# Second attention layer, end of a batch: reciprocals of twelve heads early, four heads' sums in a compact tile, bias joined to the split

## What was changed

Heads 0 to 11 keep one row each in a tile of 12x512 (`s_early`), which DVE inverts in four pieces of 12x128 (`inverse(0..3)`). Heads 12 to 15 have their sums laid out four rows of 128 a head, in a tile of 16x128 (`s_last`), which one reciprocal inverts (`inverse_last`). B0 to B2 use the early tile, B3 the compact one, with four matmuls of 16x128 and a second 0/1 matrix. In the device loop the B's stand between nV2, nV3 and nV4; in the last batch B0 to B2 stand in steps 17 to 19 of the last group and B3 after two of the four transposes. ACT adds the bias while it makes the hi part, straight from `oa`, and DVE's lo part adds the bias and subtracts hi in one instruction; both now go by feature tile k, and O0 waits for all four. The semaphore `v_biased` goes.

```diff
-    out += [] if last else [f"nV{t}" for t in range(TT + 1)]
-    return out + [f"B{k}" for k in range(KT)] + [f"O{t}" for t in range(TT)]
+    out += [f"B{k}" ...] if last else ["nV0", "nV1", "B0", "nV2", "B1", "nV3", "B2", "B3", "nV4"]
+    return out + [f"O{t}" for t in range(TT)]
...
 # SP
+                        if h < EARLY:
+                            sp.dma_start(s_early[h:h + 1, :], row)...
+                        else:
+                            sp.dma_start(s_last[(h - EARLY) * TT:(h - EARLY + 1) * TT, :], row as 4 x 128)...
 # ACT
+                    def as_hi_(k):
+                        if k == 0: wait pv_step BSTEP
+                        wait pb_free of B{k}
+                        act.activation(AS[0][:, :, k, :], oa[:, k, :], ACT.Identity, bias=par("v_b1", k))
+                    not last: hi nV0, hi nV1, o_out(15), as_hi_(0), hi nV2, as_hi_(1), hi nV3, as_hi_(2), as_hi_(3), hi nV4
+                    last:     o_out(15), as_hi_(0..2), turned_mlp 0, 1, as_hi_(3), turned_mlp 2, 3
 # DVE
+                        dve.reciprocal(s_early[:, q * P:(q + 1) * P])      # inverse(q)
+                        dve.reciprocal(s_last)                             # inverse_last, after the sums of all heads
+                        dve.scalar_tensor_tensor(AS[1][:, :, k, :], oa[:, k, :], bias, AS[0][:, :, k, :], add, subtract)
+                    not last: o_sum(14), inverse(0), inverse(1), lo nV0, inverse(2), inverse(3), lo nV1, o_sum(15),
+                              scaled(0), as_lo_(0), lo nV2, scaled(1), as_lo_(1), lo nV3, inverse_last,
+                              scaled(2), as_lo_(2), scaled(3), as_lo_(3), lo nV4, adds of O0 to O3
+                    last:     steps 12 to 15: inverse(0..3); steps 17 to 19: scaled(0..2); then o_sum(14), o_sum(15),
+                              as_lo_(0..2), inverse_last, turned_mlp 0, scaled(3), turned_mlp 1, as_lo_(3), turned_mlp 2, 3
 # PE
+                        B{k}: wait result n-2 read; k == 0: wait four inverses; k == 3: wait five
+                    not last: ..., values(78), values(79), B0, nV2, B1, nV3, B2, B3, nV4, O0 to O3
+                    last:     steps 17 to 19: B0, B1, B2 behind values; then turn_mlp 0, 1, B3, turn_mlp 2, 3, O0 to O3
 # start of the kernel, DVE
-            link(dve.tensor_copy(pick, 16 rows of ident, 16x512))
+            dve.tensor_copy(pick, 12 rows, 12x512)
+            link(dve.tensor_copy(pick_last, 16 rows, 16x512))
```

More of the change, by code:

```diff
@@ L79 @@
 OPEN_NORM = 4
+EARLY = H - HG
 LAG = 4
@@ L108, in results @@
         out += [u for _, _, u in sorted(fillers(c, last) + turn)]
-    out += [] if last else [f"nV{t}" for t in range(TT + 1)]
-    return out + [f"B{k}" for k in range(KT)] + [f"O{t}" for t in range(TT)]
+    out += [f"B{k}" for k in range(KT)] if last else ["nV0", "nV1", "B0", "nV2", "B1", "nV3", "B2", "B3", "nV4"]
+    return out + [f"O{t}" for t in range(TT)]
 FIRST = ([f"nT{k}" for k in range(KT)] + ["nC", "nQ0", "nK0", "nKC0", "nQ1", "nK1", "nKC1"]
@@ L339, in program @@
         r_ready = sem("r_ready")
-        v_biased = sem("v_biased")
         as_hi = sem("as_hi")
@@ L1132, in batch @@
                         hi(b, "nV1")
[L1133 to L1136, removed]
-                    else:
-                        for u in range(4):
+                        o_out(H - 1)
+                        as_hi_(0)
+                        hi(b, "nV2")
+                        as_hi_(1)
+                        hi(b, "nV3")
+                        as_hi_(2)
+                        as_hi_(3)
+                        hi(b, "nV4")
+                    else:
+                        o_out(H - 1)
+                        for k in range(KT - 1):
+                            as_hi_(k)
+                        for u in range(2):
                             turned_mlp(LAYERS[1], 0, u, 2 + u % 2)
[L1140 to L1147, removed]
+                        as_hi_(KT - 1)
+                        for u in range(2, 4):
+                            turned_mlp(LAYERS[1], 0, u, 2 + u % 2)
                 for u in split_by_act(FIRST):
@@ L1569, in batch @@
                     o_sum(H - 2)
[L1571 to L1574, removed]
                     if not last:
+                        inverse(0)
+                        inverse(1)
                         lo(b, "nV0")
+                        inverse(2)
+                        inverse(3)
                         lo(b, "nV1")
-                    o_sum(H - 1)
@@ L1579, in batch @@
-                    if not last:
-                        lo(b, "nV2")
-                    else:
[L1582 to L1585, removed]
+                        o_sum(H - 1)
+                        for k in range(2):
+                            scaled(k)
+                            as_lo_(k)
+                            lo(b, f"nV{k + 2}")
+                        inverse_last()
@@ new lines, in batch @@
+                        for k in range(2, KT):
+                            scaled(k)
+                            as_lo_(k)
+                        lo(b, "nV4")
+                    else:
+                        o_sum(H - 1)
+                        for k in range(KT - 1):
+                            as_lo_(k)
+                        inverse_last()
+                        turned_mlp(LAYERS[1], 0, 0, 2)
+                        scaled(KT - 1)
+                        turned_mlp(LAYERS[1], 0, 1, 3)
+                        as_lo_(KT - 1)
@@ L1595, in batch @@
[L1595 to L1604, removed]
+                    for t in range(TT):
+                        n = use1(f"O{t}", last)
+                        dve.wait_ge(pb_full, at(0, b, USES, n + 1))
+                        dve.wait_ge(xres_biased, at(0, b, TT, t + 1))
+                        dve.tensor_tensor(tok[:, t, :], bank[n % 2][:, :], tok[:, t, :], ALU.add).then_inc(pb_free, 1)
@@ L1995, in batch @@
                                 project(b, u, part, n, last)
+                            if not ahead and i >= 17:
+                                spread_inverse(i - 17)
                             if ahead and i == TURN:
```

93 lines of the change are left out of this document (70 added, 23 removed).

## What the kernel has to compute

```
h    = concat([ctx, x])                            # 512 context rows + 64 latents
q    = x @ q_w + q_b;   k, v = h @ kv_w + kv_b     # 64 latents are keys too
attn = softmax(mask(q k^T / 32))                   # per head, over 576 keys
o    = attn @ v                                    # 16 heads x 32
x    = x + o @ out_w + out_b                       # then rmsnorm, gelu MLP
```

## Baseline

| | us |
|---|---|
| runs (3), median | 1831.68 (1827.63 to 1835.1) |
| profiled execution, its own time | 1841.25 |
| span of the profile | 1839.4 |
| PE busy | 1642.5 (89%) |
| DVE / ACT / POOL busy | 1010.6 / 700.5 / 542.0 |

### Profiler output for the unedited kernel

The page is one execution under the profiler, slowest core; times in us unless marked ns, Lnnn a source line. Parts: engine busy times, 40 slices in busy tenths (PEclk is TensorE's granted clock), DMA queues, the critical chain, the costliest instruction groups (busy, mean ns, idle before and its releaser), DMA issues.

```text
span 1839.4 us, 23103 instructions
## 1 busy us (share of the span) xinstructions
PE 1642.5 (89%) x6993; PEld 1228.5 (67%) x6993; DVE 1010.6 (55%) x1612; ACT 700.5 (38%) x1260; POOL 542.0 (29%) x543
## 2 busy tenths in 40 slices
PE   5778887899999998889988999899987789999998
PEld 4667775667878886556655666666643567787886
DVE  4665565654343335577757856784877364334333
ACT  3433333431111111367557746673776232111111
POOL 2232245404040414134423423351366310404000
PEclk9788898999999998799989999898986799999999
DMA  5012023501010224323222323222221500101011
GB/s 179 1 41 64 23 86 104 182 1 46 0 46 0 80 83 150 94 82 108 79 70 90 104 62 102 84 94 71 84 71 41 206 30 0 46 1 45 0 45 46
DMA packets 60731, 126.13 MB, mean 69 GB/s; under 512 B 10398, under 2 KB 10723, under 8 KB 60643
## 3 DMA queue, kind: packets, MB, share of 16 engines
q1 hardware_dynamic: 53602, 102.08, 17.1%
q0 software_dynamic: 7040, 23.07, 4.2%
HBM read 90.25 MB, written 34.60 MB: 68 GB/s over the span
## 4 chain that ended last, share of the span: by engine, by line
PE 70%; DVE 14%; issue 7%; ACT 4%; DMA 2%; POOL 1%; SPq 1%; DVEq 0%; ACTq 0%; POOLq 0%
PE bank L2067 19%; PE bank L2055 17%; PE bank L1929 5%; DVE RA L1271 4%; PE bank L1925 3%; PE bank L2026 3%; DVE FA L1504 3%; PE bank L1979 3%; PE bank L1964 3%; PE bank L1980 2%; PE bank L1942 2%; PE bank L1727 2%; PE bank L1946 2%; PE bank L1751 2%; PE bank L1802 1%
## 5 line engine op out<-in xcount | busy, mean ns | idle before, releaser
L2067 PE MATMUL bank<-W,RA 128*128 128x512 f32 x1536 | 387.3, 405 | 23.7 <-DVE RA L1271 23.6
L2055 PE MATMUL bank<-RA,W 128*128 (+1 forms) x1536 | 375.5, 396 | 2.7 <-issue 2.3
L2067 PEld LDWEIGHTS bank<-W,RA 128*128 128x128 f32 x1536 | 292.0, 192 | 98.1 <-DVE RA L1271 29.1
L2055 PEld LDWEIGHTS bank<-RA,W 128*128 128x128 f32 x1536 | 288.2, 188 | 75.3 <-issue 6.0
L844 POOL TENSOR_TENSOR RA<-FA,RA 128x512 fp32r<-128x512 f32 (+1 forms) x160 | 215.1, 1348 | 404.3 <-ACT FA L1107 404.1
L1163 ACT ACTIVATE FA<-bank,cols 128x512 f32<-128x512 f32 x128 | 88.1, 688 | 563.1 <-PE bank L2055 563.0
L1271 DVE TENSOR_TENSOR RA<-FA,RA 128x512 fp32r<-128x512 f32 (+2 forms) x308 | 272.6, 887 | 45.7 <-ACT FA L1107 32.0
L1634 DVE CAST RA<-FA 128x512 fp32r<-128x512 f32 x128 | 63.7, 498 | 369.6 <-ACT FA L1163 369.4
L1106 ACT ACTIVATE RA<-bank 128x512 fp32r<-128x512 f32 (+1 forms) x320 | 193.4, 604 | 150.1 <-PE bank L1964 145.9
L1504 DVE TENSOR_REDUCE FA<-bank 128x1 f32<-128x512 f32 x256 | 169.0, 685 | 61.8 <-PE bank L1942 60.6
L1107 ACT ACTIVATE FA<-bank 128x512 f32<-128x512 f32 (+1 forms) x320 | 193.1, 603 | 0.0
(11 more groups left out here) (149 smaller groups left out, 1842.2 us busy)
## 6 DMA issues: line engine op xcount, KB each, us to landing
RA<-k_parts SPq DMA_DIRECT2D x96, 144.0 KB
FA<-after_layer SPq DMA_DIRECT2D x12, 1024.0 KB, 6.2
RA<-q_parts SPq DMA_DIRECT2D x96, 128.0 KB
k_parts<-FA SPq DMA_DIRECT2D x16, 576.0 KB, 2.9
after_att<-FA SPq DMA_DIRECT2D x32, 256.0 KB, 2.1
q_parts<-FA SPq DMA_DIRECT2D x16, 512.0 KB, 2.7
raw<-in_L_xattn_mlp_w_dram POOLq DMA_DIRECT2D x32, 256.0 KB, 3.4
RA<-after_att SPq DMA_DIRECT2D x12, 512.0 KB, 8.1
```

What stands on the lines that cost most here:

```text
L2055: op = pe.matmul(bank[FC1_BANK[i]][:, :], W[:, slot, a, k, i * P:(i + 1) * P], yT_[:, ds(b * (2 * KT * S) + (d * KT + k) * S, S)], start=( ...
L2067: op = pe.matmul(bank[4 + t][:, :], gs[:, a, i, t * P:(t + 1) * P], W[:, slot + 1, d, i, :], start=(i == 0 and a == 0 and d == 0), stop=(i ...
```

## Measured

Change in run time: -0.55%.

The changed kernel took 1823.49 us in the median of 19 runs (1816.03 to 1828.47), the kernel before 1834.92 in 19 runs beside them: 11.4 us less, a ratio of 0.9945 with a 95% interval of 0.9933 to 0.9958. The forecast was 13.3 us less, or 1818.4 us with a range of 1813 to 1824, so sign and range hold, the range at its upper edge: the kernel before came out 3.2 us above the 1831.68 that the forecast started from, and the gain 1.9 us smaller. The parts do not all hold: the loops gave what was said in another way, and the last batch gave over a third less.

The account below looks back on a forecast made before the run. PE carries 70% of the chain, so gains come only where it stands still or runs at low clock. Loops 6.9 plus last batch 6.8 minus start 0.4 make 13.3 us less: 1818.4 us, range 1813 to 1824.

Parts of the forecast that it names:

- The path in the loops: Looped batches, last value pair to O: O can start at 15.85 us instead of 16.95, gaining 1.1 a batch.
- The early reciprocals: DVE's four pieces of 0.95 us end near 907.1 in the first batch, before B0 needs them; cost nothing.
- The DMA of the four short rows: Looped batches, head 15's sums: lands by 6.7 us at the latest, against 10.1 for the reciprocal's start; costs nothing.
- The clock in the loops: Looped batches: low clock costs O 2.5 us a batch; the middle, 1.2, was taken as won back.
- The stretch from nV3's end to nV4: Looped batches, 8.5 to 12.4 us: longest without value matmuls, 3.9 with 1.7 idle, on the edge for the clock.
- The rival in which the clock holds: All three looped batches keep full clock and win back 2.5 us each: 17.2 less, 1814.5 us; chance 0.2.
- The last batch's end: Last batch, head 15's o_out to O: O starts at 9.0 us instead of 18.1, 9.1 less.
- The attention's delay: Last batch, B0 to B2 moved into the attention: it ends 2.3 us later, bounds 0.9 and 4.
- The wait for the reciprocals: Last batch, PE at B0's place in step 17 holds back the scores of steps 18 and 19 for 1.4 us.
- the slower rival: 16-row B's pull the clock down at once: loops lose 15 us, last batch 3 of 6.8; 1843.3 us; chance 0.04.
- The start: Kernel start: a second 0/1 matrix adds a copy of 0.43 us on the chain; price 0.4, range 0 to 0.5.
- the rival in which the clock gives nothing back: Looped batches: clock falls in the 3.9 us stretch, nV4 and O slow; 9.2 less, 1822.5 us; chance 0.17.

Follow-up runs that it names:

- experiment 3: Changed kernel with six dense matmuls, result unused, between B2 and B3 of the looped batches; 1818.76 us, ratio 0.9918 to the kernel before.
- experiment 6: Changed kernel with the last batch's B0 to B2 behind its last value pair and the looped compact reciprocal ahead of nV3's lo part; 1819.73 us, ratio 0.9929.
- experiment 7: Changed kernel with late last-batch B0 to B2, compact reciprocal before nV3's lo, and three dense matmuls between looped B2 and B3; 1814.55 us, ratio 0.9923.
- experiment 12: Changed kernel, late last-batch B0 to B2, compact reciprocal before nV3's lo, three dense matmuls between looped B2 and B3, timed again; 1818.97 us, ratio 0.9921.
- experiment 4: Kernel before with thirteen dense matmuls, result unused, between B3 and O of the looped batches; 1828.76 us, ratio 0.9978.
- experiment 9: Changed kernel with three dense matmuls, result unused, behind each B of the last group's steps 17 to 19; measured once, 1828.67 us.
- experiment 5: Kernel before with two dense matmuls behind each of B0 to B2 and thirteen behind B3 in the looped batches; 1838.07 us, ratio 1.0031.
- experiment 2: Changed kernel with the compact reciprocal ahead of nV3's lo part in the looped batches; 1820.62 us, ratio 0.9923 to the kernel before.
- experiment 10: The changed kernel itself, timed again on one chip beside the kernel before; 1824.81 us, ratio 0.9947.
- Experiment 8: Changed kernel with last-batch B0 to B2 behind the last value pair and five dense matmuls at each of steps 17 to 19; measured once, 1822.88 us.
- experiment 11: Changed kernel with late last-batch B0 to B2 and the looped compact reciprocal ahead of nV3's lo part, timed again; 1819.08 us, ratio 0.9919.

## Afterwards

### Why the prediction came out as it did

**The path in the loops: right.** PE's wait before nV3 is 0.77 us (0.7 said); the compact reciprocal starts 10.5 us after t = 0 (10.1), the last lo part ends at 16.04, so that O could start at 16.2 (15.85), and starts at 16.13 where the clock holds: 0.8 us gained on the path, for 1.1. That is a little later than the 15 to 16 that was to show the path; where the clock falls O starts at 17.05 and 16.83, about where it was. The early reciprocals are covered in the loops: B0 starts at 907.94, with the last value pair issued. The DMA of the four short rows was never what was waited for: in all eleven profiles with the compact tile its reciprocal starts 0.03 us after DVE's instruction before it.

**The clock in the loops: right in sum, wrong in place.** I took 1.1 us from the path and 1.2, half of O's low clock, 2.3 a batch; measured 2.4. That the sum fits is partly luck. O's low clock went altogether (11.4 to 11.6 us in the three batches), and where the clock fell it fell under nV4, which then held O back by 0.7 to 0.9 and took about all of the path's gain; the tail is 0.82 longer for it. The stretch from nV3's end to nV4 was rightly named as the one on the edge: it fell in two of three profiled batches, and in 12 of 15 tails with this order. The rival in which the clock holds is what experiment 3 and the tails of experiment 6 show.

The Trainium skill, "TensorE: Matmul & The Clock Gate", in the section on HAM oscillation, has idle gaps as what brings the clock down. In the loops the runs agree in part: with the wait before B3 shortened or filled it fell in 2 of 9 and 0 of 3 tails, for 12 of 15, but in 2 of 6 with both (experiments 7 and 12). In experiments 4 and 9 they do not: it fell near 915.9 and 1398.2 after PE had been busy without a stop since 913.54 and 1394.84.

**The last batch's end: right.** o_out(15) to O 9.08 us (9.0 said). To the last add, the mean of three profiles with the old last batch (the kernel before and experiments 4 and 5: 32.36, 31.14, 31.16) is 31.6, and of four with the new one (the changed kernel, experiments 2, 3 and 10: 22.51, 22.35, 22.56, 22.41) 22.5: 9.1 less, as forecast.

**The attention's delay: the step that failed.** It stands in the prediction as "Three pairs add 3.0. PE's later idle, 2.13 for POOL before the last value pairs, absorbs about as much", for 2.3 us with bounds of 0.9 and 4. Over the same profiles o_out(13) to o_out(15) was 9.97, 10.11 and 10.15 before, and 16.02, 15.13, 14.45 and 14.45 after: 4.9 more, outside the bounds (4.3 more if counted from o_out(12), still outside). The wait for the reciprocals was below the 1.4 I had put: 0.97, 0.48, 0.27 and 0.27 in these four profiles. Two terms were mis-sized. The pairs took 1.09 + 2.07 + 2.07 = 5.2 us in the changed kernel's profile and in experiment 2, because the clock fell after the first, and 4.3 in experiments 3 and 10, where it fell after or in the second: 4.8 on the mean, for 3.0. And at half clock the value and score matmuls beside them fill PE altogether, so that the idle that was to absorb them was gone: wait and pairs make 5.25 on the mean, the delay is 4.9, so 0.3 was absorbed, for 2.1.

That the fall goes with the B's is what all profiles show: in the five with B's in steps 17 to 19 (experiment 9 has them too) the clock fell 1.1 to 3.4 us after B0 began, and in the nine without it stayed at 1.00 for the last 5.6 us of the attention and more. Experiment 8 prices the other case: 4.2 us of dense matmuls at full clock cost 1.5. The share of DVE's multiplies isn't separated by a run; the windows have DVE idle for half of the time and more while PE has no idle time. What the prediction had in hand was the slower rival, which put 3 us on the last batch for attention matmuls at half clock; it was given to the loops and the last batch together, as one case of 0.04, when the last batch alone had it. Measured, the last batch gives 9.1 - 4.9 = 4.2 us (4.8 from o_out(12)), for 6.8.

**The start.** The two copies of the 0/1 matrices (start, us, engine, line) against the earlier trace rows:

```profile
17.10 0.42 DVE L1305 COPY rows_<-ident 12x512 f32<-12x512 f32 x1
17.53 0.42 DVE L1308 COPY rows_<-ident 16x512 f32<-16x512 f32 x1
```

They are 0.42 us more on DVE, as said. Whether the chain pays it can't be told: o_out(0) of the first batch comes at 778.8 to 785.0 in the fourteen profiles, whatever the code.

**The sum**: 7.2 + 4.2 - 0.4 = 11.0 us, for 13.3 forecast and 11.4 measured. Two numbers of the prediction don't follow from its terms: 1.4 a batch on the path and 9 in the last batch make 16.4 less, 1815.3 as the range's lower end and not 1813; and the rival in which the clock gives nothing back counts 6.3 for the last batch where the forecast has 6.8. Neither changes how the forecast came out.

**What stays open** is what decides whether the clock falls in a given tail. With PE's wait of 1.54 us before B3 it fell in 12 of 15, with that wait shortened or filled in 4 of 18; but the same code held in one execution and fell in another. Narrow matmuls went ahead of the fall in steps 17 to 19, but they aren't needed for a fall: ahead of B0's place the clock was at 0.50 in the kernel before as well. Whether B's with 128 rows (zeros below) would keep it up was not tried.

### What to carry to other kernels

Work moved into a stage in which an engine has idle time is priced with that engine at both clocks: at the low one the idle time may be gone, and then all of the work and the slowdown of its neighbours show. Before a change is called done, read which instruction stands ahead of the one that ends the path: here a reciprocal of 0.95 us behind a lo part that was itself still waiting cost 1 us a batch. And narrow matmuls that are hidden by an engine's idle time at full clock aren't hidden when the clock falls behind them; with the B's at the end of the batch the last batch was 2.5 us shorter (experiments 10 and 11).

### What had not been expected of the hardware

- TensorE's granted clock fell from 1.00 to 0.50 with the engine busy without a stop, among or right behind matmuls of 12 or 16 rows: near 915.9 in experiment 4 (busy since 913.54), 916.9 in experiment 5 (since 912.00) and 1398.2 in experiment 9 (since 1394.84), in the last two with dense matmuls of 128 rows between the narrow ones, and near 1086.6 in experiment 4 (since 1082.79) after 0.8 us of dense matmuls.
- A pair of 12x512 matmuls took 1.09 us at clock 1.00 and 2.07 at 0.50, so 0.5 and 1.0 for each record, where a record of O took 0.24 (11.45 us for 48) and a dense one, nearly all at the low clock, 0.41 (5.33 for 13): more than twice as much for the same columns. The rows don't say why.
- B3, eight records of 16x128, took 1.12 us at full clock, as much as a pair of 512 columns (1.09 to 1.12): the compact tile costs PE nothing more.
